# Top-64 attention: key and query rows moved by SBUF transfers, seen-masks dealt out among the rounds, whole-block sums one contest round sooner

## The edit

In the setup, GpSimd fills `kf` with its bias column and `qf` with zeros; SyncE then copies, with one transfer per head, 8 rows of `kt`, `qt` and `mxn` to their places in `kf` and `qf` (48 transfers per batch). The matmuls with `sel`, their ScalarE evictions and `sel` itself go; `qf` holds all four groups. In a transition, `seen` of the next group is called twice after round jt = 2 and twice in round jt = 3, with the last part of `front` between, instead of four times after round 3; the `keep_busy` matmuls of `seen` stay in the first group alone, and those ahead of `before` go. `before` of a later group writes PSUM banks 4 to 6 instead of 0 to 2 and waits for all but the last eviction of the contests; `weigh` waits for the last evictions instead of the copy `cta`.

```diff
+        def summed(m, j):
+            return ps[j if m == 0 else 4 + j]
+            @block.sync
+            def _(sp):
+                sp.wait_ge(s["kfz"], 1)
+                sp.wait_ge(s["tke"], 1)
+                for h in range(H):
+                    m, i = divmod(h, G)
+                    sp.dma_start(kf[R * i:R * i + HD, m, :], kt[HD * h:HD * h + HD, :]).then_inc(s[f"kf{m}"], 16)
+                sp.wait_ge(s["qfz"], 1)
+                sp.wait_ge(s["tke"], 2)
+                for h in range(H):
+                    m, i = divmod(h, G)
+                    sp.dma_start(qf[R * i:R * i + HD, m, :], qt[HD * h:HD * h + HD, :]).then_inc(s[f"qf{m}"], 16)
+                sp.wait_ge(s["mxn"], 1)
+                for h in range(H):
+                    m, i = divmod(h, G)
+                    sp.dma_start(qf[R * i + HD:R * i + 2 * HD, m, :], mxn[HD * h:HD * h + HD, :]).then_inc(s[f"qf{m}"], 16)
@@ tensor @@
-                for m in range(NG):
-                    if m < 2:
-                        t.wait_ge(s["tke"], 2)
-                    else:
-                        t.wait_ge(s["kfe"], m - 1)
-                    t.matmul(ps[4 + m % 2][:, :], sel[:, m, HD:HD + P], kt[:, :], start=True, stop=True).then_inc(s["kfp"], 1)
                 def spread_keys(m, i):
-                    t.wait_ge(s["kfe"], m + 1)
+                    t.wait_ge(s[f"kf{m}"], 16 * G)
-                def q_rows(m, bank):
-                    t.matmul(bank[:, :], sel[:, m, HD:HD + P], qt[:, :], start=True, stop=False)
-                    t.matmul(bank[:, :], sel[:, m, 0:P], mxn[:, :], start=False, stop=True).then_inc(s["qfp"], 1)
-                t.wait_ge(s["ce"], 2)
-                t.wait_ge(s["mxn"], 1)
-                q_rows(0, ps[6])
                 def front(m, part):      # part 2
+                        t.wait_ge(s["ed"], G * m + 2)
                         turn_group(ps[3], lambda at: flat(qss)[:, at:at + P], G * m, "qsp")
-                        t.wait_ge(s["k2e"], 2 * m + 2)
-                        turn_group(ps[1], lambda at: flat(kss)[:, at:at + P], G * m, "ksp")
-                        t.wait_ge(s["qme"], m + 1)
-                        if m >= 1:
-                            q_rows(m, ps[0])
+                        turn_group(ps[2], lambda at: flat(kss)[:, at:at + P], G * m, "ksp")
                 def seen(m, i):
-                    if i >= 2:
-                        keep_busy(max(2 * m - 1, 0), 3)
+                    if i >= 2 and m == 0:
+                        keep_busy(0, 3)
                 def before(m):
-                    t.wait_ge(s["wa"], 2 * TB * (m + 1))
-                    t.wait_ge(s["wd"], 2 * TB * (m + 1))
+                    t.wait_ge(s["wa"], 2 * TB * (m + 1) - 1)
+                    t.wait_ge(s["wd"], 2 * TB * (m + 1) - 1)
+                    if m >= 1:
+                        t.wait_ge(s["se"], 2 * TB * m)
+                        t.wait_ge(s["ex"], TB * (2 * m + 1))
                 def weigh(m):
                     if m + 1 < NG:
-                        t.wait_ge(s["cta"], m + 2)
+                        t.wait_ge(s["wa"], 2 * TB * (m + 2))
+                        t.wait_ge(s["wd"], 2 * TB * (m + 2))
                     for jt in range(TB):
                         value(2 * m, jt)
                         score(2 * m + 1, jt)
-                        if more and jt < 3:
+                        if more and jt < 2:
                             front(m + 1, jt)
+                        if more and jt == 2:
+                            seen(m + 1, 0)
+                            seen(m + 1, 1)
                         if more and jt == 3:
-                            for i in range(G):
-                                seen(m + 1, i)
+                            seen(m + 1, 2)
+                            front(m + 1, 2)
+                            seen(m + 1, 3)
                     if more:
-                        keep_busy(2 * m + 2, 4)
                         before(m + 1)
@@ gpsimd, at its start @@
+                g.tensor_copy(kf[:, :, :].rearrange("p m n -> p (m n)"), col[:, 0:1].broadcast_to([P, NG * S])).then_inc(s["kfz"], 1)
+                g.memset(qf[:, :, :], 0.0).then_inc(s["qfz"], 1)
```

More of the change, by code:

```diff
@@ L1121 @@
 LATE_WEIGHTS = ("la_w", "la_e", "la_wo", "la_mask", "gm_w", "gm_cols", "gm_row", "sm_gate", "sm_w1", "sm_w2",
-                "sa_w", "sa_wo", "sa_desc", "sa_sel", "sa_cols", "sa_ones", "sl_w", "sl_cols")
+                "sa_w", "sa_wo", "sa_desc", "sa_cols", "sa_ones", "sl_w", "sl_cols")
 def place_late(nc, env, ctx):
@@ L1653, in sparse_attention @@
     fixed, to_first = env.sa_half[0:1, 5 * P:6 * P], env.sa_half[:, 6 * P:6 * P + R]
-    sel, col, all_one = env.w["sa_sel"], env.w["sa_cols"], env.w["sa_ones"]
+    col, all_one = env.w["sa_cols"], env.w["sa_ones"]
     index = col[:, 1:1 + TB]
@@ L1677, in sparse_attention @@
         kf = sb("k_rows", [P, NG, S])
-        qf = sb("q_rows", [P, 2, S])
+        qf = sb("q_rows", [P, NG, S])
         ct = sb("won_before", [P, TB - 1, S], F16)
@@ L1700, in sparse_attention @@
         ex = sb("exp", [P, 3, 2, NW])
-        s = semaphores(nc, ctx, LN_SEMS + "pj pje keep tk tke oh cn ce sg mx mxn side vz kfp kfe kr ca cd kn ra rb rse wsum "
-                                          "k1p k1e k2p k2e qsp qse qwp qwe qmp qme qfp qfe ksp kse ep ed dp dq wa wd "
-                                          "cp cta ctd sc ex va se wg lz rz no y pc")
+        s = semaphores(nc, ctx, LN_SEMS + "pj pje keep tk tke oh cn ce sg mx mxn side vz kr ca cd kn ra rb rse wsum "
+                                          "k1p k1e k2p k2e qsp qse qwp qwe qmp qme ksp kse ep ed dp dq wa wd "
+                                          "cp cta ctd sc ex va se wg lz rz no y pc kfz qfz kf0 kf1 kf2 kf3 qf0 qf1 qf2 qf3")
         by_head = lambda x: x[:, 0:TB * H * R].rearrange("p (c h r) -> p c h r", c=TB, h=H)
@@ L1711, in quad @@
             return slice(R * (h % G), R * (h % G) + R)
+        def summed(m, j):
+            return ps[j if m == 0 else 4 + j]
         with nc.Block() as block:
+            @block.sync
[14 more added lines that the diff above has]
+                    sp.dma_start(qf[R * i + HD:R * i + 2 * HD, m, :], mxn[HD * h:HD * h + HD, :]).then_inc(s[f"qf{m}"], 16)
+                for m in range(NG):
+                    sp.wait_ge(s[f"qf{m}"], 2 * 16 * G)
             @block.tensor
@@ L1751, in add_beaten @@
                     if x == 0:
-                        t.wait_ge(s["kfe"], NG)
+                        t.wait_ge(s["tke"], 2)
                         if m >= 2:
@@ L1840, in seen @@
                         t.wait_ge(s["wd"], 2 * TB)
-                    elif i % 2 == 0:
-                        t.wait_ge(s["qfe"], m + 1)
+                    elif i < 2:
+                        t.wait_ge(s["k2e"], 2 * m + 2)
+                        t.wait_ge(s["qwe"], m + 1)
+                        t.wait_ge(s["qme"], m + 1)
+                    elif i == 3:
+                        t.wait_ge(s["qse"], m + 1)
                         t.wait_ge(s["kse"], m + 1)
-                    else:
-                        t.wait_ge(s["k2e"], 2 * m + 2)
-                        t.wait_ge(s["qse"], m + 1)
                     if i >= 2:
@@ L1866, in contest @@
                         t.wait_ge(s["rse"], NG)
-                        t.wait_ge(s["qfe"], 1)
+                        t.wait_ge(s["ce"], 2)
                     elif m >= 1 and x == 0 and j == 0:
@@ L1888, in before @@
                                 at = (j * H + h) * R + HD * (1 - x)
-                                ins = t.matmul(ps[j][R * i:R * i + R, :], ko_flat[:, at:at + R], won[:, h // 2 % 3, h % 2, x, j, :],
+                                ins = t.matmul(summed(m, j)[R * i:R * i + R, :], ko_flat[:, at:at + R], won[:, h // 2 % 3, h % 2, x, j, :],
                                                start=(x == 0), stop=(x == 1), skip_group_check=True)
@@ L1895, in score @@
                     m, n = p // 2, TB * p + jt
-                    if n == 0:
-                        t.wait_ge(s["ce"], 2)
                     if jt == 0 and p % 2 == 0:
-                        t.wait_ge(s["qfe"], m + 1)
+                        t.wait_ge(s[f"qf{m}"], 2 * 16 * G)
                     if n == 0:
@@ L1909, in score @@
                         ins = t.matmul(ps[6 + hh][:, 0:width[jt]], kf[r, m, jt * P:(jt + 1) * P],
-                                       qf[r, m % 2, jt * P:S], start=False, stop=True, skip_group_check=True)
+                                       qf[r, m, jt * P:S], start=False, stop=True, skip_group_check=True)
                     ins.then_inc(s["sc"], 1)
@@ L2012, in _ @@
                 a.activation(qt[:, :], ps[4][:, :], ACT.Copy).then_inc(s["tke"], 1)
-                for m in range(NG):
-                    a.wait_ge(s["kfp"], m + 1)
-                    a.activation(kf[:, m, :], ps[4 + m % 2][:, :], ACT.Identity, bias=col[:, 0:1]).then_inc(s["kfe"], 1)
```

(24 more changed lines are left out.)

## The program it belongs to

```python
q = sparsify(proj(wq), 1); k = sparsify(proj(wk), 1); v = sparsify(proj(wv), 1)  # largest |feature| of 8, per head
scores = einsum('bhqd,bhkd->bhqk', q, k) / sqrt(8)                               # 16 heads, 512 x 512
scores = where(causal, -inf, scores)
topk_vals, topk_idx = top_k(scores, 64)
attn = softmax(scatter(-inf, topk_idx, topk_vals))
out = einsum('bhqk,bhkd->bhqd', attn, v)
x = layernorm(x + out @ wo.T)
```

## Where the time went without the edit

| what | before |
|---|---|
| median time of 3 runs | 4002.81 us |
| profiled execution: its own time, its span | 4006.54 us, 4004.7 us |
| PE busy | 3260.3 us (81%) |
| DVE busy | 2465.2 us (62%) |
| ACT busy | 1505.4 us (38%) |
| POOL busy | 992.4 us (25%) |
| granted TensorE clock, mean | 0.845 |
| first batch: eviction of the transposed keys, then queries, to SBUF begins (L2011, 0.60 us; L2012) | at 1936.91 and 1937.41 us |
| first batch: setup's counting matmuls on PE (L1726) | 1938.90 us, 2.31 us long |
| first batch: first key comparison on VectorE (L2197) | 1947.14 us |
| `moe_w` weight transfer from HBM, 256 KB each in the page's list | 2.7 us from issue to landing |

### Its profile

One profiled execution on the slowest core, in us unless ns is written; L12 is line 12 of the kernel. 1 busy time (PEld: TensorE's weight loads), 2 busy tenths in 40 slices (PEclk: granted clock), 3 DMA queues, 4 the chain that ended last, 5 costly groups with the idle time before them and its releaser, 6 DMA issues. The chain is left out here.

```text
span 4004.7 us, 47347 instructions
## 1 busy us (share of the span) xinstructions
PE 3260.3 (81%) x17712; PEld 1608.9 (40%) x17712; DVE 2465.2 (62%) x3663; ACT 1505.4 (38%) x2290; POOL 992.4 (25%) x585
## 2 busy tenths in 40 slices
PE   5788888888777799689798689798688798688897
PEld 1222222222235566345245345245345245245345
DVE  1898888888875433655655554655645664645664
ACT  3444444444423333222443222443223443223442
POOL 1666666666640000030300020300020300110200
PEclk7788888898877799899698798698799698798698
DMA  1000000000000100200000200000200000200000
GB/s 50 0 1 6 6 1 12 1 1 1 1 2 3 39 18 18 94 1 1 1 1 1 92 1 1 1 1 1 92 1 1 0 1 1 91 1 1 1 1 4
DMA packets 21883, 54.92 MB, mean 14 GB/s; under 512 B 7405, under 2 KB 13007, under 8 KB 19612
## 3 DMA queue, kind: packets, MB, share of 16 engines
q1 hardware_dynamic: 21660, 51.96, 3.5%
HBM read 50.91 MB, written 1.05 MB: 13 GB/s over the span
## 5 line engine op out<-in xcount | busy, mean ns | idle before, releaser
L238 POOL TENSOR_TENSOR mamba_states<-mamba_states,mamba_c_of_state 128x1024 f32<-128x1024 f32 x256 | 601.4, 2354 | 395.2 <-DVE mamba_states L203 395.2
L203 DVE TENSOR_TENSOR_SCAN mamba_states<-mamba_da,bank 128x1024 f32<-128x1024 f32 x256 | 584.8, 2284 | 7.9
L285 ACT ACTIVATE mamba_da<-bank 128x1022 f32<-128x1022 f32 x256 | 261.6, 1022 | 573.7 <-PE bank L392 455.1
L380 PE MATMUL bank<-mamba_dtu,mamba_selectors 32*128 32x512 f32 x1024 | 378.9, 743 | 56.5 <-DVE mamba_states L203 56.5
L165 DVE TENSOR_TENSOR bank<-bank,mamba_b_of_state 128x1024 f32<-128x1024 f32 x256 | 311.9, 1218 | 153.9 <-PE bank L380 152.4
L392 PE MATMUL bank<-mamba_dt,mamba_a_of_state 32*128 32x512 f32 x1024 | 378.7, 739 | 4.0 <-ACT mamba_da L285 4.0
L804 POOL MEMSET x3context_t_three_times<- 128x9 f32 x4 | 0.4, 106 | 795.8 <-POOLq L2301 795.8
L380 PEld LDWEIGHTS bank<-mamba_dtu,mamba_selectors 32*128 32x128 f32 x1024 | 102.7, 208 | 217.9 <-DVE mamba_states L203 108.3
L2249 DVE SCALAR_TENSOR_TENSOR sa_exp<-bank,sa_exp 128x1024 f32<-128x1024 f32 (+3 forms) x128 | 105.3, 823 | 118.1 <-PE bank L1936 117.1
L2241 DVE TENSOR_SCALAR sa_won<-bank 128x1024 f16<-128x1024 f32 x128 | 153.8, 1220 | 37.5 <-PE bank L1877 37.5
L407 PE MATMUL bank<-mamba_states,mamba_selectors 128*32 128x512 f32 x1024 | 175.4, 768 | 1.4 <-POOL mamba_states L238 1.4
(11 more groups left out here) (481 smaller groups left out, 6677.0 us busy)
## 6 DMA issues: line engine op xcount, KB each, us to landing
lt_decay<-in_lt_decay SPq DMA_DIRECT2D x4, 4096.0 KB, 16.6
gm_w<-in_gm_w SPq DMA_DIRECT2D x8, 1024.0 KB, 5.8
moe_w<-in_moe_w SPq DMA_DIRECT2D x18, 256.0 KB, 2.7
lt_wq<-in_lt_wq SPq DMA_DIRECT2D x4, 1024.0 KB, 18.6
mamba_w_x_and_taps<-in_mamba_taps SPq DMA_DIRECT2D x4, 640.0 KB, 3.9
lt_rope<-in_lt_rope SPq DMA_DIRECT2D x4, 512.0 KB, 17.7
lt_wo<-in_lt_wo SPq DMA_DIRECT2D x4, 512.0 KB, 20.4
mamba_w<-in_mamba_w SPq DMA_DIRECT2D x4, 404.0 KB, 4.3
```

Of the source, the lines that this page charges most:

```text
L203: v.tensor_tensor_scan(hs[:, g % RH, :, :].rearrange("p f s -> p (f s)"), dA[:, g % RD, :, :].rearrange("p f s -> p (f s)"), psU(g).rearra ...
L238: p.tensor_tensor(h, h, Cn[:, task % 2, None, :].broadcast_to([P, 2, S]), ALU.mult).then_inc(s["m_hc"], 1)
L285: a.activation(dA[:, i % RD, :, 1:S], psA[:, :, 1:S], ACT.Exp).then_inc(s["m_da"], 1)
L380: ins = t.matmul(psU(i)[:, j, :], sU[rows, q, :], dtu[rows, k % 2, f, :], start=True, stop=True)
```

## Expected

TensorE was taken to set the pace. Setup 32 us plus transitions 55 us made 87 us off, less some 7 us for a lower clock: predicted 3923 us, range 3893 to 3963 us.

## On the chip

Run time went down by 0.65%.

The changed kernel takes 3979.53 us (median of 5 runs, 3972.38 to 3981.98) against 4002.81 us (5 runs, 3994.85 to 4010.63) before: ratio 0.9935, 95% interval 0.9916 to 0.9953. That is 23 us faster; 80 were forecast.

The account below looks back on a forecast made before the run.

Parts of the forecast that it names:

- That matmul work taken from TensorE comes off nearly in full: Rounds and transitions: TensorE sets the pace, so removed matmuls shorten the end time; 4.6 us net in each of twelve transitions.
- 1 us for new waits: Transitions: about 1 us set against the 5.6 us gain, as seen-masks on VectorE now run beside the selects.
- The 7 us set aside for a lower clock: Whole kernel: some 7 us taken off the 87 us gain for stretches where TensorE, with less to do, clocks lower.
- The strongest case against: Transitions: without busy matmuls the clock halves, costing 120 us in twelve against 87 gained, about 4035 us; held unlikely, slower 0.03.
- The rival that the new order, with its waits of 1.0 to 1.4 us, is to blame: Transitions: follow-up runs' alternative, not in the forecast, that the new order's waits bring the clock down; no chance given.
- Setup: Setup per batch: key rows by transfer gain about 4.5 us, query rows about 3.5 us net; together 8 us.
- Block sums before the last eviction: Transitions: sums no longer wait for the last contest evictions, so four busy matmuls ahead of them go, 1.89 us each transition.

## Looking back

### Why the prediction was wrong: the clock was held up by the work that went

**Main cause.** The change is 23 us faster and not 80 because TensorE's clock falls in the transitions from one group of heads to the next. The three transitions of a batch lie between the first select and the inversion of the third group; in the first batch this stretch is 116.1 us at a granted clock of 0.93 before and 120.0 us at 0.73 after. Half-clock time, the time in that stretch at the granted level of 0.50 (1.2 GHz), rises from 20 to 65 us per batch (means). A stretch at half clock costs at most half its length where TensorE sets the pace, so 45 us more of it are up to 22 us per batch, 90 us in four (an estimate from these numbers). The busy time bears it out: the removed matmuls had taken 16.9 us of TensorE in the first batch's transitions, but it is busy 113.2 us there after and 111.7 us before (means), so the matmuls that stayed take 18 us longer per batch, some 74 us in four. That is what swallowed the work taken away.

**That matmul work taken from TensorE comes off nearly in full: wrong.** The prediction summed 5.6 us per transition, of matmuls that lay out the query rows and of busy matmuls (whose result nobody reads), less 1 us for new waits, to 55 us in twelve. The stretch with the transitions grew by 2.6 us per batch instead, 10 us in all. The error is not in the durations of the removed matmuls: without them the rest ran slower. Taking the busy matmuls alone out of the kernel before made it 54 us slower (4061.2 us). Moving all key and query rows by transfer, with all busy matmuls left in place, gave 4015.8 us and a half-clock time of 60 us; with the query-row matmuls put back into the transitions and the setup's transfers kept, it was 3992.6 us and 26 us.

**The 7 us set aside for a lower clock: the term that was mis-sized.** Against these 7 us stand the 74 us above. The strongest case against had named the mechanism, a fall to half clock in each transition; it put 10 us on each, where 6 us are measured in the mean of the three, and was held unlikely because the last four busy matmuls already ran at the lower clock (1.89 us for four, against 0.82 us for three earlier). That argument looked at one short stretch of 3.6 us (2087.0 to 2090.6 us, granted 0.55). The contests ahead of it ran at the higher clock in the kernel before (0.99 from 2073 to 2087 us), and that was what there was to lose: after the change they run at 0.50 in the second and third transitions of the batch. Not each of the three falls: the first keeps 0.77.

**The rival that the new order, with its waits of 1.0 to 1.4 us, is to blame: not borne out.** TensorE's idle time in the stretch with the transitions rises by 1.1 us per batch only, from 5.7 to 6.8 us, less than the 1 us per transition that was set aside for waits. With the order undone and no busy matmuls the kernel took 4021.7 us at half-clock time 81 us, slower than the changed one by 42 us. With busy matmuls and two unread fp32 matmuls per transition filled in, the new order kept the clock (half-clock time 31 us, 4020.7 us). The busy matmuls alone did not do it in the new order (78 us, 4025.1 us).

**Setup: right in kind, too large.** Forecast 8 us per batch, measured 5.7. The first key comparison starts 6.47 us after the keys are copied, before 9.63: 3.2 us gained, not 4.5. The first four transfers take 4.2 us, not 2.7, as SyncE issues one every 0.68 us, but TensorE waits only 0.61 us for them. The larger loss is again the clock: the eight matmuls that spread these keys take 2.40 us at a granted 0.50, where they took 1.14 us at 1.00, and the comparison starts 2.18 us behind their start instead of 1.20. From the first comparison to the last rank's copy the setup is 1.1 us longer than before (34.0 against 32.9 us, means). From the start of that copy to the first eviction of a contest it is 3.8 instead of 6.7 us on average, 2.9 us gained where 3.5 were forecast.

**Block sums before the last eviction: right.** In the second transition of the first batch they start 0.11 us before it begins. With order and sums both undone, and no busy matmuls, the kernel took 42 us more than the changed one; what the sums give by themselves was not measured. Most of those 42 us are the clock: in the first batch 6.3 of 8.8 us are the same matmuls running longer (half-clock time 81 against 65 us, means), and 2.5 us are waits.

**What lies outside.** In the profiled executions 21 us of the 34 lie outside this stage, in code that is unchanged but for one weight load less. The cross attention behind it, first batch, takes 54.4 us at a granted clock of 0.87, before 58.4 us at 0.80. From the fourth inversion to the first matmul of the layer behind the cross attention it is 55.0 us in every batch after and 58.9 before, which is 16 of the 21 us; but the kernel before with only its busy matmuls taken out has both lengths in one execution, 55.0 us in three batches and 58.9 us in one. The part outside varies from 3019 to 3043 us among the eight profiled kernels, so how much of it this change earns is open. Open too is which property of the matmuls holds the clock; the runs only tell with which of them it stayed.

### What to carry to other kernels

When a stage bound by TensorE is trimmed, read the granted clock stage by stage before summing: if the matmuls to be removed stand next to a stretch at full clock, price its fall to half as a main case, and test the removal of each piece by itself. Filling that nobody reads is no free cure: here it brought the clock back, and the kernel still took 41 us more than without it, about half of that in this stage. The gain that can be traced to the code is the shorter setup, 5.7 us per batch, and it too would have been larger at the higher clock.

### What the runs showed of the hardware

- The clock fell without an idle stretch. In the changed kernel TensorE was busy 13.40 us of the 13.70 before 2056 us at a granted 0.99, and 25.89 of the next 27.30 us at 0.50. The Trainium skill (TensorE: Matmul & The Clock Gate, Part 1, What's actually happening) says that "the default state is throttled, and activity releases the throttle". The runs agree in direction, as half-clock time rose from 20 to 79 us per batch when only the busy matmuls went; but a high busy share in the profile, 13.40 of 13.70 us, did not keep the clock up.
- The same instructions can run at either level inside one execution: 129.00 us and 118.90 us in two batches of the kernel with rows by transfer. Twice 10 us are 0.5% of this kernel's time, with no difference in the code.
- Transfers of 16 KB inside SBUF (8 partitions x 2 KB) were issued by SyncE every 0.68 us: 16 in 10.83 us. The fourth had landed 4.2 us after the first was issued.
